# Cross-attention and a quantised feed-forward on one core: half-precision operand pairs with on-chip scales in place of fp32r pairs, P turned by DMA, and a new order of TensorE's unit

## The chip, the core and the metric

The kernel runs on one core of a Trainium2 chip. The metric is the device time of one execution in microseconds. The profile is of one execution, whose first to last instruction is its span.

## The reference

There are 1024 tokens (16 sequences of 64) of width 512. First comes cross-attention with 32 query heads and 8 key/value heads of width 128. Keys and values are made from the context and from the layer-normalised tokens together, so each sequence has 128 keys for its 64 queries. Then comes a feed-forward part whose weights are rounded to three values and whose activations are rounded to 8 bits. Both parts are added to the tokens.

```python
q = (latents @ Wq).reshape(bsz, q_len, HEADS, HEAD_DIM).transpose(0, 2, 1, 3)
k = (kv @ Wk).reshape(bsz, kv_len, KV_HEADS, HEAD_DIM).transpose(0, 2, 1, 3)
v = (kv @ Wv).reshape(bsz, kv_len, KV_HEADS, HEAD_DIM).transpose(0, 2, 1, 3)
q = rms_norm(q, q_norm_w)
k = rms_norm(k, k_norm_w)
scores = jnp.einsum('bhgqd,bhkd->bhgqk', qg, k) * scale
probs = jax.nn.softmax(scores.astype(jnp.float32), axis=-1).astype(q.dtype)
out = jnp.einsum('bhgqk,bhkd->bhgqd', probs, v)
...
x = x + _L0_xattn_ref(_layernorm(x, axis=-1), ctx_4096, Wq, Wk, Wv, Wo, q_norm_w, k_norm_w)
x = x + _L0_ffn_ref(_layernorm(x, axis=-1), w_gate, w_up, w_down)
```

## The kernel before

The attention is cut into 64 **units**: 8 groups (a key/value head with its four query heads) times 8 tiles of 128 tokens (two sequences). Unit n is group n // 8, tile n % 8. Every fp32 operand of a product is held as two parts, high and low, and `parts` makes a product of three matmuls: high by high, high by low, low by high. In the projections, in P by V and in the output product both parts are of type fp32r (4 bytes); in the scores they are fp16 already, since K and Q are normalised to a known size first.

TensorE's unit is written out in `step`: K and V of unit n into bank `b_kv` (24 matmuls of 256 columns), P by V of unit n-3 into `b_ot` (6 of 256), scores of n-2 into `b_s` (12 of 128), Q of n into `b_q` (12 of 512), the output product of n-3 into `b_o` (12 of 512), and the transposition of P of n-2 into `b_pt` (4 of 128, fp32). Each product has one bank.

Around it, for every unit, ScalarE makes high parts (`pt_hi`, `v_hi`, `ot_hi`, weights), sums of squares of K and Q, and the exponentials; VectorE makes the low parts by subtraction, normalises Q and K, takes row maxima, divides P by its sums and adds the output product to `acc`. GpSimd makes powers of -1/2 and the low halves of K and Q (`low_k`, `low_q`). SyncE issues all DMAs: weights, the turning of K (`turn_k`, one DMA_TRANSPOSE) and of Q (`turn_q`, two), and the feed-forward weights. The weights of the next group come in eight pieces of 640 columns, one for each unit: ScalarE's and VectorE's `split_w` turn each into its two parts. The tokens' rows are transposed on TensorE (`transpose_lat`).

Units 0 to 7 and 56 to 63 are written out, and units 8 to 55 run in a loop. From unit 57 on VectorE and ScalarE also round the feed-forward weights, three pieces of 704 columns a unit (`tern`), and the last attention steps are interleaved by hand with the first feed-forward tiles. The rest of the feed-forward part is a pipeline over 8 tiles (`ff_step`).

## Time and profile before

| | us |
|---|---|
| median of three runs | 765.59 (764.41 to 765.7) |
| the profiled execution | 765.98 |
| its span | 764.2 |
| TensorE busy | 740.2 (97%) |
| VectorE busy | 533.2 (70%) |
| ScalarE busy | 465.2 (61%) |
| GpSimd busy | 295.8 (39%) |

What lies around the span of the profiled execution is 765.98 - 764.2 = 1.8 us. A busy share is an average over stages. The stretches used below are bounded by the first K and V matmul of units 0, 8 and 56 and by the end of the last unit, so that each is one stage: start, first group, six groups of the loop, last group, passage to the feed-forward part, feed-forward part. Matmuls overlap in the records (one of 512 columns shows 0.39 us, but the next starts 0.23 us after it), so the pace is read from the starts, not from the durations.

### The profile page before, as it was taken

The page shows a single profiled execution, that of the slowest core. Times are in us where ns is not written, and L with a number is a line of the kernel's source. Part 1 is how long each engine was busy: PE and PEld are TensorE (multiplying, and loading weights), DVE is VectorE, ACT ScalarE, POOL GpSimd, SP SyncE. Part 2 cuts the span into 40 slices and gives each one's busy share as a digit, 9 for nine tenths or more (in the row PEclk, how much of TensorE's full clock was granted, in tenths as well). Part 3 has the DMA queues.
Part 4 walks back from the last instruction along what each step waited for, and adds up shares of the span by engine and source line. Part 5 has one row for each costly group of instructions (what it writes and reads, how often), then busy time and mean ns, then how long its engine had stood idle before and what let it go on. Part 6 is the DMA issues. An engine that isn't in the chain of part 4 may idle for free.

```text
span 764.2 us, 15462 instructions
## 1 busy us (share of the span) xinstructions
PE 740.2 (97%) x5016; PEld 638.0 (83%) x5016; DVE 533.2 (70%) x1151; ACT 465.2 (61%) x1763; POOL 295.8 (39%) x442
## 2 busy tenths in 40 slices
PE   7799999999999999999999999999999999979997
PEld 6689888899998889999888899998889888755663
DVE  6877766666666666666666666666666889967984
ACT  5555565665565656555566565565655677755884
POOL 3654444434443443444344434443443344510200
PEclk9999999999999999999999999999999999989998
DMA  8453344333344433333444333344434355510011
GB/s 292 101 122 83 87 97 94 81 78 87 87 94 94 94 88 74 86 87 89 94 94 94 80 76 87 88 94 94 94 90 117 71 149 154 140 31 1 28 42 42
DMA packets 127667, 70.32 MB, mean 92 GB/s; under 512 B 107024, under 2 KB 113296, under 8 KB 127632
## 3 DMA queue, kind: packets, MB, share of 16 engines
q1 hardware_dynamic: 127632, 69.90, 38.0%
q8 instruction: 17, 0.28, 0.2%
q14 instruction: 18, 0.15, 0.1%
HBM read 42.60 MB, written 2.10 MB: 58 GB/s over the span
## 4 chain that ended last, share of the span: by engine, by line
PE 85%; DVE 6%; ACT 3%; DMA 2%; POOL 2%; issue 1%; SPq 1%; DVEq 0%; POOLq 0%; ACTq 0%
PE b_o L1100 8%; PE b_o L1102 7%; PE b_o L1101 7%; PE b_q L1100 7%; PE b_kv L1100 7%; PE b_kv L1101 7%; PE b_kv L1102 7%; PE b_q L1102 7%; PE b_q L1101 7%; PE b_pt L1152 4%; PE b_o L1264 2%; PE b_ot L1100 2%; PE b_s L1100 2%; PE b_ot L1101 2%; PE b_ot L1102 2%; PE b_s L1102 2%
## 5 line engine op out<-in xcount | busy, mean ns | idle before, releaser
L514 ACT ACTIVATE prob<-b_s,s_neg,wstat 128x128 f32<-128x128 f32 x256 | 113.8, 455 | 64.1 <-DVE s_neg L749 64.1
L1100 PE MATMUL b_kv<-w_parts,kvt_hi 128*128 (+1 forms) x512 | 149.7, 292 | 2.0 <-DVE kvt_lo L725 2.0
L1102 PE MATMUL b_kv<-w_parts,kvt_lo 128*128 (+1 forms) x512 | 144.5, 282 | 0.0
L1101 PE MATMUL b_kv<-w_parts,kvt_hi 128*128 (+1 forms) x512 | 144.4, 282 | 0.0
L418 POOL TENSOR_TENSOR qs<-qn,qs 128x512 f16<-128x512 f32 x64 | 76.9, 1202 | 173.4 <-DVE qs L743 173.4
L747 DVE TENSOR_REDUCE s_max<-b_s 128x4 f32<-128x512 f32 x64 | 44.1, 689 | 94.0 <-PE b_s L1102 94.0
L1100 PE MATMUL b_o<-w_parts,ot_hi 128*128 (+1 forms) x256 | 101.8, 398 | 6.8 <-DVE ot_lo L771 6.5
L1100 PE MATMUL b_q<-w_parts,kvt_hi 128*128 (+1 forms) x256 | 105.3, 411 | 0.2 <-DVE w_parts L697 0.2
L1102 PE MATMUL b_o<-w_parts,ot_lo 128*128 (+1 forms) x256 | 100.8, 394 | 0.0
L1101 PE MATMUL b_o<-w_parts,ot_hi 128*128 (+1 forms) x256 | 100.7, 393 | 0.0
L1102 PE MATMUL b_q<-w_parts,kvt_lo 128*128 (+1 forms) x256 | 100.4, 392 | 0.0
L1101 PE MATMUL b_q<-w_parts,kvt_hi 128*128 (+1 forms) x256 | 100.2, 391 | 0.0
L1100 PEld LDWEIGHTS b_kv<-w_parts,kvt_hi 128*128 128x128 f32 x512 | 97.6, 191 | 2.8 <-issue 1.6
L1101 PEld LDWEIGHTS b_kv<-w_parts,kvt_hi 128*128 128x128 f32 x512 | 97.8, 191 | 0.0
L1102 PEld LDWEIGHTS b_kv<-w_parts,kvt_lo 128*128 128x128 f32 x512 | 97.5, 191 | 0.0
L493 ACT ACTIVATE pt_hi<-b_pt 128x512 fp32r<-128x512 f32 x64 | 38.3, 599 | 94.2 <-PE b_pt L1152 94.2
L413 POOL TENSOR_TENSOR ks<-kn,ks 128x256 f16<-128x256 f32 x64 | 43.2, 675 | 129.2 <-DVE ks L762 129.2
L498 ACT ACTIVATE sq_junk<-b_kv 128x128 bf16<-128x128 f32 x128 | 34.1, 272 | 86.5 <-PE b_kv L1102 86.5
L787 DVE TENSOR_TENSOR acc<-b_o,acc 128x512 f32<-128x512 f32 x64 | 44.1, 690 | 59.7 <-PE b_o L1102 59.7
L543 ACT ACTIVATE sq_junk<-b_q 128x128 bf16<-128x128 f32 x256 | 67.3, 280 | 3.4 <-PE b_q L1102 3.4
L408 POOL TENSOR_TENSOR q_r<-q_v,half 128x4 f32<-128x4 f32 x64 | 65.8, 1029 | 5.0
L1100 PEld LDWEIGHTS b_o<-w_parts,ot_hi 128*128 128x128 f32 x256 | 48.6, 190 | 20.4 <-DVE ot_lo L771 7.9
(139 smaller groups left out, 1825.2 us busy)
## 6 DMA issues: line engine op xcount, KB each, us to landing
raw<-w_attn SPq DMA_DIRECT2D x56, 320.0 KB, 3.4
...
qt<-qs SPq DMA_TRANSPOSE x128, 2.7
...
```

What stands on the lines that cost most here:

```text
L408: pool.tensor_tensor(q_r[:, :], q_v[:, :], half[:, :], ALU.pow).then_inc(q_r_done, 1)
L413: pool.tensor_tensor(ks[:, 1, :], kn[:, :, :].rearrange("p b d -> p (b d)"), ks[:, 0, :], ALU.subtract).then_inc(ks_lo_done, 1)
L418: pool.tensor_tensor(qs[:, 1, :], qn[:, :, :].rearrange("p h d -> p (h d)"), qs[:, 0, :], ALU.subtract).then_inc(qs_lo_done, 1)
L493: act.activation(pt_hi[:, :], b_pt[:, :], ACT.Copy).then_inc(pt_hi_done, 1)
L498: i = act.activation(sq_junk[:, b, :], b_kv[:, 2 * b * HD:(2 * b + 1) * HD], ACT.Square, scale=1.0 / LIFT, accum_out=k_ss[:, b:b + 1])
L514: e = act.activation(prob[:, i, :], b_s[:, i * P:(i + 1) * P], ACT.Exp, bias=s_neg[:, i:i + 1], scale=s_scale, accum_out=p_sum[:, i:i + 1])
L543: i = act.activation(sq_junk[:, 2 + h, :], b_q[:, h * HD:(h + 1) * HD], ACT.Square, scale=1.0 / LIFT, accum_out=q_ss[:, h:h + 1])
L747: dve.tensor_reduce(s_max[:, :], b_s[:, :].rearrange("p (i k) -> p i k", i=4), AX.X, ALU.max).then_inc(max_done, 1)
L787: dve.tensor_tensor(acc[:, at:at + HID], b_o[:, :], acc[:, at:at + HID], ALU.add).then_inc(acc_done, 1)
L1100: pe.matmul(dst, hi, rhi, start=first, stop=False)
L1101: pe.matmul(dst, hi, rlo, start=False, stop=False)
L1102: return pe.matmul(dst, lo, rhi, start=False, stop=last)
```

## The change

1. **fp16 pairs.** Every product of the attention takes fp16 high and low parts. So that they fit, each weight matrix of a group and each context tile gets a power of two as its scale, made on the chip: ScalarE sums squares (`w_squares`, eight pieces a group, and `c_squares`), VectorE casts the sums (`w_sums`), TensorE adds them over partitions by a matmul with ones (`w_stat`), VectorE, GpSimd and VectorE make the scale of it (`w_norms`, `w_power`, `w_scales`), and the constants of the norms and of the output follow (`w_epsilons`, `q_epsilons`, `k_epsilons`, `o_scales`). For groups 1 to 7 this chain runs inside one unit of the group before; for group 0 it stands ahead of the first matmul.
2. **P turned by DMA.** `normalise` casts P to fp16 (`ps`), GpSimd subtracts the low half (`low_p`), and SyncE turns both halves with one DMA_TRANSPOSE (`turn_p`). The transposition on TensorE and the high and low parts of it on ScalarE and VectorE (`high_pt`, `low_pt`) are gone. The normalised tokens are turned by DMA too (`turn_lat`).
3. **Order of the unit.** K and V of n, scores of n-2, output product of n-4 (was n-3), Q of n, P by V of n-3.
4. **Pieces and places.** The weights come as 2 pieces of 512 and 6 of 704 or 672 columns. Their squares are taken in four units of a group and their splits in five (tables `stats_in`, `splits_in`), not one piece in every unit. Group 1's first five splits stand together in unit 7. All 64 units are written out.
5. **Tail.** The last attention steps and the first feed-forward tiles are interleaved in another order.

```diff
@@ tables
+def stats_in(n):
+    g, j = n // TILES + 1, n % TILES
...
+    when = {1: (0, 1, 2), 2: (3, 4, 5), 3: (6, 7)} if g == 2 else {0: (0, 1), 1: (2, 3), 2: (4, 5), 3: (6, 7)}
+def splits_in(n):
+    g, j = n // TILES + 1, n % TILES
...
+    if g == 1:
+        return [(1, i) for i in {7: (0, 1, 2, 3, 4)}.get(j, ())]
+    now = [(g - 1, i) for i in ({0: (5, 6), 1: (7,)} if g == 2 else {0: (6,), 1: (7,)}).get(j, ())]
+    if g < GROUPS:
+        now += [(g, i) for i in {5: (0, 1), 6: (2, 3), 7: (4, 5)}.get(j, ())]
+def chain_in(n):
...
+    if g < GROUPS and j == (6 if g == 1 else 4):
+        return g, 0
@@ SyncE
+            def turn_lat(t):
+                sp.wait_ge(lat_hi_done, t + 1)
+                sp.wait_ge(lat_lo_done, t + 1)
+                sp.dma_start_transpose(lat_rows(t), xs[:, t % 2, :, :].rearrange("p a c -> p (a c)")).then_inc(lat_in[t % 2], 16)
+            def turn_p(n):
+                sp.wait_ge(ps_lo_done, n + 1)
+                need(sp, pv_mm, n - 1)
+                sp.dma_start_transpose(pt[:, n % 2, :, :, :].rearrange("p a i r -> p (a i) r"),
+                                       ps[:, :, :].rearrange("p a c -> p (a c)")).then_inc(pt_in[n % 2], 16)
@@ GpSimd
+            def low_p(n):
+                pool.wait_ge(ps_hi_done, n + 1)
+                pool.tensor_tensor(ps[:, 1, :], prob[:, :, :].rearrange("p i k -> p (i k)"), ps[:, 0, :],
+                                   ALU.subtract).then_inc(ps_lo_done, 1)
@@ ScalarE
+            def w_squares(g, i):
...
+                act.activation(w_junk[:, done % 3, 0:width], w_loaded(g, i), ACT.Square,
+                               accum_out=w_ss[:, i:i + 1]).then_inc(w_sq_done, 1)
-            def high_pt(n):
-                act.wait_ge(pt_mm, n + 1)
-                act.activation(pt_hi[:, :], b_pt[:, :], ACT.Copy).then_inc(pt_hi_done, 1)
@@ VectorE
+            def w_norms(g, part):
+                a, b = mats(g, part)
+                dve.wait_ge(w_stat_mm, chain_no(g, part) + 1)
+                dve.tensor_scalar(w_norm[:, a:b], b_wstat[:, a:b], TOP ** -2, NORM_MIN, ALU.mult, ALU.max).then_inc(w_norm_done, 1)
-            def low_pt(n):
-                dve.wait_ge(pt_hi_done, n + 1)
-                dve.tensor_tensor(pt_lo[:, :], b_pt[:, :], pt_hi[:, :].bitcast(F32), ALU.subtract).then_inc(pt_lo_done, 1)
             def normalise(n):
...
+                dve.wait_ge(pn_done, n + 1)
+                if n >= 1:
+                    dve.wait_ge(pt_in[(n - 1) % 2], 16 * ((n - 1) // 2 + 1))
+                dve.tensor_copy(ps[:, 0, :], prob[:, :, :].rearrange("p i k -> p (i k)")).then_inc(ps_hi_done, 1)
@@ TensorE
+            for n in range(UNITS):
...
+                kv_rows(n)
+                if n >= 2:
+                    scores(n - 2)
+                if chain_in(n):
+                    w_stat(*chain_in(n))
...
+                    out_product(n - 4)
...
+                queries(n)
...
+                if n >= 3:
+                    pv(n - 3)
```

TensorE, a full unit of the first group before (names: `b_kv` K and V, `b_ot` P by V, `b_s` scores, `b_q` Q, `b_o` output product, `b_pt` P transposed). The first row of each product is shown, with its waits.

```order
L1100 MATMUL b_kv<-w_parts,kvt_hi 128x256 [waits v_lo_done,ctx_lo_done,lat_lo_done]
...
L1100 MATMUL b_ot<-pt_hi,v_hi 128x256 [waits pt_lo_done]
...
L1100 MATMUL b_s<-kt,qt 128x128 [waits exp_done,kt_in1,qt_in]
...
L1100 MATMUL b_q<-w_parts,kvt_hi 128x512 [waits qn_done]
...
L1100 MATMUL b_o<-w_parts,ot_hi 128x512 [waits acc_done,ot_lo_done]
...
L1152 MATMUL b_pt<-ident,prob 128x128 [waits pn_done]
```

TensorE, a unit of the third group now (`ws` the weights, `ot` the attention output, `pt` P turned).

```order
L1362 MATMUL b_kv<-ws,kvt 128x256 [waits v_lo_done]
...
L1362 MATMUL b_s<-kt,qt 128x128 [waits exp_done,kt_in1,qt_in]
...
L1362 MATMUL b_o<-ws,ot 128x512 [waits acc_done,ot_lo_done]
...
L1362 MATMUL b_q<-ws,kvt 128x512 [waits qn_done]
...
L1362 MATMUL b_ot<-pt,v_hi 128x4x64 [waits ot_lo_done,pt_in0]
```

P by V moved from behind K and V to the unit's end and waits for a DMA (`pt_in`) where it waited for VectorE. The output product moved ahead of Q, and the transposition is gone.

VectorE, from one unit's output addition to the next before (the loop has the same order).

```order
L731 TENSOR_TENSOR pt_lo<-b_pt,pt_hi 128x512 [waits pt_hi_done]
L737 TENSOR_TENSOR qn<-b_q,q_r 128x512 [waits qs_lo_done,q_r_done]
...
L747 TENSOR_REDUCE s_max<-b_s 128x4 [waits s_mm]
...
L771 TENSOR_TENSOR ot_lo<-b_ot,ot_hi 128x2x4x64 [waits ot_hi_done]
...
L766 TENSOR_TENSOR v_lo<-b_kv,v_hi 128x256
L778 RECIPROCAL p_inv<-p_sum 128x4 [waits exp_done]
L780 TENSOR_TENSOR prob<-prob,p_inv 128x512 [waits inv_done]
...
L697 TENSOR_TENSOR w_parts<-raw,w_parts 128x640
L787 TENSOR_TENSOR acc<-b_o,acc 128x512 [waits o_mm]
```

VectorE, unit 8 now, from its two weight pieces on to the next unit's start.

```order
L857 SCALAR_TENSOR_TENSOR ws<-w_raw,w_s,ws 128x704 [waits w_hi_done]
L857 SCALAR_TENSOR_TENSOR ws<-w_raw,w_s,ws 128x672 [waits w_hi_done]
L967 TENSOR_REDUCE s_max<-b_s 128x4 [waits s_mm]
...
L987 SCALAR_TENSOR_TENSOR v_lo<-b_kv,v_s,v_hi 128x128 x2
L999 RECIPROCAL p_inv<-p_sum 128x4 [waits exp_done]
L1001 SCALAR_TENSOR_TENSOR prob<-prob,p_inv 128x512 [waits inv_done]
L1007 CAST ps<-prob 128x512 [waits pt_in1,pn_done]
L1012 SCALAR_TENSOR_TENSOR acc<-b_o,o_inv,acc 128x512 [waits o_mm,o_inv_done]
L994 SCALAR_TENSOR_TENSOR ot<-b_ot,ot 128x512 [waits ot_hi_done]
L958 TENSOR_TENSOR qn<-b_q,q_r 128x512 [waits qs_lo_done,q_r_done]
```

The row for P's low part is gone from the head of the unit. A cast of P has come in that waits for the DMA of the unit before (`pt_in`), and the two weight pieces stand ahead of the row maximum, where one piece stood behind the division of P.

SyncE, a unit of the third group now, with two weight pieces in it. Before, a unit had no row for P and one weight piece.

```order
L383 DMA_TRANSPOSE pt<-ps 128x8x128 [waits pv_mm,ps_lo_done]
L370 DMA_TRANSPOSE qt<-qs 128x8x64 [waits s_mm,qs_lo_done]
L370 DMA_TRANSPOSE qt<-qs 128x8x64
L348 DMA w_raw<-w_attn 128x704 [waits w_lo_done]
L348 DMA w_raw<-w_attn 128x672 [waits w_lo_done]
L358 DMA abs_raw<-w_ffn 128x352 [waits abs_done]
L377 DMA_TRANSPOSE kt<-ks 128x4x128 [waits s_mm,ks_lo_done]
```

P's turn is issued first in each unit, ahead of Q's two and of K's.

## Rows read from the trace of the kernel before

**Rows 1.** The page: span, busy time by engine, and DMA rate in 40 slices.

```profile
span 764.2 us, 15462 instructions
...
PE 740.2 (97%) x5016; PEld 638.0 (83%) x5016; DVE 533.2 (70%) x1151; ACT 465.2 (61%) x1763; POOL 295.8 (39%) x442
...
GB/s 292 101 122 83 87 97 94 81 78 87 87 94 94 94 88 74 86 87 89 94 94 94 80 76 87 88 94 94 94 90 117 71 149 154 140 31 1 28 42 42
```

**Rows 2.** Busy time by stage: us; PE, PEld, DVE, ACT, POOL; PEclk, DMA share, GB/s.

```profile
583.06:667.20 84.14, 83.63 (x562) 72.69 (x561) 71.50 (x159) 59.23 (x208) 36.37 (x56) 1.00 0.51 131
667.20:702.20 35.00, 28.47 (x178) 20.57 (x176) 24.07 (x57) 20.10 (x42) 3.37 (x9) 0.90 0.13 33
702.20:764.20 62.00, 55.61 (x381) 32.64 (x378) 47.26 (x108) 43.03 (x71) 7.47 (x18) 0.97 0.09 34
91.86:583.06 491.20, 491.20 (x3364) 440.41 (x3362) 320.10 (x673) 290.32 (x1248) 204.97 (x289) 1.00 0.39 88
0.00:9.97 9.97, 7.11 (x42) 6.76 (x43) 4.95 (x12) 4.92 (x7) 1.60 (x12) 1.00 0.78 257
9.97:91.86 81.89, 74.17 (x503) 64.98 (x503) 65.33 (x147) 47.57 (x189) 41.98 (x61) 1.00 0.48 122
```

**Rows 3.** Timeline of TensorE over one loop unit, each product's first matmul: start, us.

```profile
306.76 0.36 PE L1100 MATMUL b_kv<-w_parts,kvt_hi 128*128 x1
...
309.70 0.28 PE L1100 MATMUL b_ot<-pt_hi,v_hi 128*128 128x256 f32 x1
...
310.43 0.23 PE L1100 MATMUL b_s<-kt,qt 128*128 128x128 f16 x1
...
311.08 0.48 PE L1100 MATMUL b_q<-w_parts,kvt_hi 128*128 x1
...
313.91 0.39 PE L1100 MATMUL b_o<-w_parts,ot_hi 128*128 x1
...
316.64 0.60 PE L1152 MATMUL b_pt<-ident,prob 128*128 128x128 f32 x4
316.99 0.36 PE L1100 MATMUL b_kv<-w_parts,kvt_hi 128*128 x1
```

**Rows 4.** Timeline of TensorE in the feed-forward part: a down product and what follows.

```profile
729.55 2.54 PE L1264 MATMUL b_o<-w_tern,hqt 128*128 128x512 bf16 x11
731.92 0.75 PE L1231 MATMUL b_kv<-w_tern,xqt 128*128 128x344 bf16 x4
```

**Rows 5.** VectorE's groups from 300 to 400 us: count, busy us, mean ns, idle before.

```profile
L697 DVE TENSOR_TENSOR w_parts<-raw,w_parts 128x640 f32 x10 | 8.1, 814 | 0.0
...
L731 DVE TENSOR_TENSOR pt_lo<-b_pt,pt_hi 128x512 fp32r<-128x512 f32 x10 | 6.9, 691 | 3.7 <-ACT pt_hi L493 3.7
...
L743 DVE CAST qs<-qn 128x512 f16<-128x512 f32 x9 | 3.8, 427 | 1.1
```

**Rows 6.** ScalarE's and GpSimd's groups from 300 to 400 us.

```profile
L418 POOL TENSOR_TENSOR qs<-qn,qs 128x512 f16<-128x512 f32 x10 | 11.6, 1164 | 28.4 <-DVE qs L743 28.4
...
L468 ACT ACTIVATE w_parts<-raw 128x640 f32 x10 | 7.3, 732 | 0.0
```

**Rows 7.** SyncE's queue in one unit (start, us to issue), and K's time to landing.

```profile
301.12 2.51 SPq L280 DMA_TRANSPOSE qt<-qs  x2
...
304.82 1.19 SPq L287 DMA_TRANSPOSE kt<-ks  x1
...
kt<-ks SPq DMA_TRANSPOSE x64, 3.4
```

**Rows 8.** VectorE's groups in units 58 to 62, the rounding of feed-forward weights.

```profile
L907 DVE TENSOR_SCALAR w_tern<-raw 128x704 bf16<-128x704 f32 x15 | 12.2, 840 | 0.0
L911 DVE TENSOR_SCALAR w_tern<-w_tern 128x704 bf16<-128x704 bf16 x15 | 4.7, 339 | 0.2
```

**Rows 9.** Timeline of TensorE: first K and V matmul of units 0 and 8.

```profile
9.97 0.36 PE L1100 MATMUL b_kv<-w_parts,kvt_hi 128*128 128x256 f32 x1 [1.23 <-DVE kvt_lo L725]
...
91.86 0.36 PE L1100 MATMUL b_kv<-w_parts,kvt_hi 128*128 x1
```

More of the change, by code:

```diff
@@ L319, in _ @@
[L319 to L333 removed]
+            turn_lat(1)
@@ L552, in _ @@
             split_ctx(0)
-            split_lat(0)
+            for t in range(1, 4):
+                c_squares(t)
+            split_lat(1)
             split_w(0, 2)
@@ L1037, in x_work, with scales_of @@
                         x_scale(i, i)
-                    elif stage == 3:
-                        int_x(i, i)
-            for n in range(UNITS - TILES, UNITS):
-                step(n, n % TILES, early=lambda: tern(turns_of(n - 1)[2:]),
-                     mid=sums if n == UNITS - TILES else lambda: tern(turns_of(n)[:2]),
-                     late=lambda: x_work(n))
+            def scales_of(g, part):
+                w_scales(g, part)
+                w_epsilons(g, part)
+                if g:
+                    q_epsilons(g)
+                    k_epsilons(g, 0, TILES)
+                    o_scales(g, 0, TILES)
+                else:
+                    for c in range(2):
+                        c_least(c)
+                    dve.wait_ge(m_inv_done, 2)
+                    o_scales(0, 0, 4)
@@ L1200, in step @@
-                if not peeled or n >= 2:
-                    transpose_p(n - 2)
-            pe.wait_ge(id_done, 1)
-            pe.wait_ge(ones_done, 1)
-            def warm(count):
-                for _ in range(count):
-                    pe.matmul(b_o[:, 0:P], ones[:, :], ones[:, :], start=True, stop=True)
-            warm(10)
-            transpose_lat(0)
-            warm(9)
-            for n in range(TILES):
-                step(n, 0, n)
-            with pe.Fori(1, GROUPS - 1) as g:
-                n0 = g * TILES
-                for j in range(TILES):
-                    step(n0 + j, n0, j)
```

1097 lines of the change are left out of this document (655 added, 442 removed).

## The prediction, made before the changed kernel ran

> **What bounds the kernel now.** I read the page's busy shares first, then busy time by stage, then TensorE's timeline over one unit. The shares already say TensorE: 740.2 of 764.2 us against 533.2 for VectorE [rows 1]. The stages show where that is strict. In the 48 loop units TensorE is busy for all of 491.20 us, 10.23 us a unit, while VectorE has 320.10 (6.67 a unit), ScalarE 290.32 (6.05) and GpSimd 204.97 (4.27) [rows 2]. The reader should see that nothing but the pace of the matmuls sets those units. The other stages are mixed: 9.97 us to the first K and V matmul, 81.89 for the first group, 84.14 for the last, 35.00 for the passage (TensorE busy 28.47, granted clock 0.90 on average, so in part at 1.2 GHz after idling) and 62.00 for the feed-forward part [rows 2]. They sum to the span, and 1.8 us lie around it. The profiled execution, 765.98, stands 0.4 us above the median.
>
> The unit's 10.23 us are read from the starts [rows 3]: K and V 2.94, P by V 0.73, scores 0.65, Q 2.83, output 2.73, transposition of P 0.35. Per matmul that is 0.122 for 256 fp32r columns, 0.23 for 512, 0.054 for 128 fp16 columns.
>
> **What the unit's matmuls cost in fp16.** The trace has two-byte products at two widths: 0.65 / 12 = 0.054 us for 128 columns [rows 3], and the down product of the feed-forward part, 11 matmuls of 512 in 731.92 - 729.55 = 2.37 us, 0.2155 each [rows 4]. A line through both gives 0.108 to 0.109 for 256. The new unit is then K and V 24 x 0.109 = 2.62, scores 0.65, output 12 x 0.2155 = 2.59, Q 2.59, P by V 6 x 0.109 = 0.65: **9.10 us**, 1.13 less. Of this 0.35 is the transposition that goes and the rest a pace that is 5 to 11% better. The far bound is no better pace at all: 10.23 - 0.35 = 9.88. I take 9.10, since both ends of the width are measured in this trace. The Trainium skill, page "TensorE: Matmul & The Clock Gate", section "Back-to-back issue gap", gives 131 ns for 512 columns in a sustained stream of loads and matmuls. The row here shows 0.2155 for just such a stream, so the trace disagrees. By the page Q and output would take 3.1 us instead of 5.2.
>
> **Whether the other engines fit in 9.1 us.** Per unit, on average:
> - VectorE: 6.67, less P's low part 0.69 [rows 5], plus the cast of P 0.43 (as Q's cast of the same shape, rows 5), plus about 0.3 for V's low part in two instructions and the small scale instructions. That is 6.7, 74%. A unit with two weight pieces has 1376 columns where 640 took 0.81 [rows 5], 0.9 more: 7.6. I lay it out in order: low part of the output from 1.3 us after the unit's start, Q normalised and cast 2.3 to 3.4, two pieces to 5.2, row maximum to 6.1, K and V to 7.7, P divided and cast 8.2 to 9.5, addition to 10.2. The next unit's first row is ready 10.4 after this start. So it fits, with 0.2 us to spare. The next K and V product needs V's low part at 9.1 and has it at 7.7.
> - ScalarE: 6.05, less P's high part 0.6, plus squares of 640 columns on average, priced as the split of as many, 0.73 and 0.2 for reading the sum [rows 6], plus 0.2 for V in two: 6.6, 72%.
> - GpSimd: 4.27 plus `low_p`, 1.16 as Q's low half [rows 6]: 5.4.
> - SyncE: Q's two turns take 2.51 us to issue, K's one 1.19 for 128 by 512 elements [rows 7]. P's is 128 by 1024, so I take 2.4. With loads of about 1.0 to 1.6 the unit needs 7.1 to 7.7 of 9.1.
>
> **P's new path.** Q of unit n-1 ends 8.5 us into its unit. ScalarE's squares, GpSimd's two powers and `low_p` of n-3 follow in line, to 12.5. P's turn is issued 12.5 to 14.9 and lands, with K's 3.4 us [rows 7] scaled up by the longer issue to 4.5, at 17, which is 7.9 in unit n. P by V of n-3 needs it at 8.45. That is 0.5 us of slack on TensorE's side. On VectorE's side the cast of P of n-2 waits for the same landing, and the addition, the next low part and Q's normalisation are queued behind it; the cast is due at 7.9 to 9, so it also just fits. What keeps a landing that is 1 us late cheap is that the output product of n-3 comes only 3.3 us into the next unit.
> The gain of a whole P chain in the background costs nothing on the path while these slacks hold. If that cover is gone, each us of delay beyond the 0.5 is a us per unit.
> The Trainium skill, page "GPSIMD Engine Reference", section "Key points", says that GpSimd contends with VectorE instructions that have two SBUF inputs. More of these run now (weight pieces, P), which speaks against the change. No row here separates this; the durations above were taken beside such instructions already.
>
> **Start.** The first K and V product waited for two weight pieces and their split and began at 9.97 [rows 9]. Now a piece must be squared, summed, scaled, then split, and ScalarE squares five pieces first; that alone gives about 14. The tokens' turn is issued behind 3.4 MB of loads, which at 292 GB/s [rows 1] take 11.7 us from about 2.4. I take 16.5 for the first product. The tile turns (2.4 us of SyncE each) and loads then lie between Q's and K's turns, 7 to 10.7 us of SyncE a unit, so units 1 to 6 take 7 to 10 us, with less TensorE work in the early ones. By the queue's order unit 7 begins at about 77.5. In unit 7 VectorE has five pieces after P, 3168 columns, 4 us, so the product of unit 8 waits for pieces to 88.4 and unit 8 itself takes 9.9. Unit 8 thus starts at **88** against 91.86 [rows 9]. I keep 84 to 95.
>
> **Loop units.** 9.9 + 47 x 9.12 = 438.6 against 491.2, **minus 52.6**. They are written out now. The written-out units before the loop ran without a gap as well.
>
> **Last group.** Three pieces of rounding a unit cost VectorE 3 x (0.84 + 0.34) = 3.5 us [rows 8]. With 6.7 less the split 0.8 this makes 9.4 plus waits: VectorE binds here. I take 10.0 for seven units and 9.3 for the first, 79.3 against 84.1, **minus 4.8**.
>
> **Passage.** TensorE's own work from the end of unit 63 is about 24 us. The chain of the last unit (Q's turn, scores, exponentials, P's turn, P by V, output) I lay out at 23.5, and the rounding of the last pieces lies between. Bounds 26 and 36; I take 31, **minus 4**. The feed-forward part is the same code: 62.
>
> **Sum.** 88.4 + 438.6 + 79.3 + 31 + 62 = 699.3, and 1.8 around it: **701 us**, 8.4% less than the median.
>
> **Rivals.**
> 1. *The neighbours of TensorE stall it in the heavy units* (two squares and a split, two splits, the scale chain with its waits on three engines). VectorE's 0.2 us of spare room and P's 0.5 speak for it, the 26% of mean idle time against. At 1.2 us in three units of each group it is 6 x 3 x 1.2 = 22: 723.
> 2. *Start and end are shorter*: the first group at the matmuls' pace (84 instead of 88.4), the last at 9.4 a unit, the passage at 26. That is 4 + 5 + 5 less: 687.
> 3. *fp16 gives no better pace in the projections.* Units of 9.88 in 56 units: 701 + 56 x 0.78 = 745. Against it: both two-byte rows.
> 4. *Slower: SyncE's queue binds.* Its other work is about 4.7 us a unit. If P's turn takes more than about 5.7 us to issue, the unit is longer than before. At 6 us it is 10.7 x 56, so 701 + 56 x 1.6 = 790. Only K's 1.19 for half the size stands against it, but the shape is one that this trace does not show.
> 5. *Wide fp16 matmuls run faster than the down product*, so that TensorE is no longer the bound. Then the busiest line of the others is: heavy VectorE units at 7.6 plus their waits, SyncE at 7.7, together about 8.5 a unit, 701 - 56 x 0.6 = 667. The down product [rows 4] speaks plainly against. This is where the page's rule named above would lead.
>
> **How the numbers follow.** My forecast (688 to 714) has 0.60, rival 1 (714 to 735) 0.19, rival 2 (680 to 688) 0.12, rival 3 0.04, rival 4 0.03, rival 5 0.01, the rest 0.01. To leave out no more than 2 in 10 I take 685 to 727. A measurement of this kernel can tell about 0.2% from no change. Faster by more than that: 0.96; within it 0.01; slower 0.03.
>
> **What would show it.** In the new profile K and V matmuls of 256 columns should start 0.109 apart and those of 512 0.2155; loop units should be 9.1 us from start to start with TensorE busy throughout; P's turn should take about 2.4 us of SyncE and land before P by V; the wait of P's cast for its DMA should be small; unit 8 should start near 88; units 57 to 63 should show TensorE waiting for VectorE. I am wrong if the loop units are above 9.4, if P by V waits for the DMA, or if unit 8 starts after 95.

## The result, and the profile after

| | before | after |
|---|---|---|
| time, median (range) | 765.64 (764.41 to 766.54), 4 runs | 728.61 (727.53 to 729.77), 4 runs |
| ratio | | 0.952, 95% interval 0.949 to 0.954 |
| profiled execution, its span | 765.98, 764.2 | 729.77, 728.0 |

The kernel is 37 us faster, where 64.6 were forecast (701, range 685 to 727). The page of the changed kernel, next to [rows 1]:

```profile
span 728.0 us, 15050 instructions
...
PE 674.1 (93%) x4767; PEld 431.7 (59%) x4774; DVE 592.9 (81%) x1331; ACT 502.6 (69%) x1916; POOL 408.1 (56%) x539
...
PEclk7898998999999999999999999999999999989999
```

TensorE lost 66 us of busy time and is no longer at 97%. The granted clock (the row PEclk, tenths of full speed) has low places in the first slices and one near the end. Busy time by stage, the columns as in [rows 2] (length; PE, PEld, DVE, ACT, POOL; PEclk, DMA share, GB/s):

```profile
15.44:102.53 87.09, 68.76 (x452) 43.00 (x452) 71.88 (x192) 59.09 (x227) 57.87 (x86) 0.91 0.65 137
102.53:137.26 34.73, 30.75 (x199) 18.87 (x200) 24.36 (x49) 20.30 (x85) 17.64 (x20) 0.90 0.70 144
137.26:549.32 412.06, 411.85 (x3014) 268.82 (x3012) 341.14 (x721) 289.60 (x1255) 262.49 (x321) 1.00 0.64 124
549.32:630.40 81.08, 75.13 (x532) 47.28 (x529) 72.08 (x167) 55.61 (x206) 48.85 (x64) 1.00 0.71 159
630.40:667.06 36.66, 28.23 (x179) 15.85 (x178) 28.34 (x63) 24.45 (x54) 7.79 (x11) 0.91 0.33 63
667.06:728.00 60.94, 53.22 (x370) 32.20 (x377) 47.35 (x110) 43.07 (x71) 7.92 (x20) 1.00 0.09 35
```

The rows are the first group, units 8 to 10, units 11 to 55, the last group, the passage, the feed-forward part. Against the forecast:

| stage | before | forecast | after | off by |
|---|---|---|---|---|
| to unit 8 | 91.86 | 88.4 | 102.53 | +14.1 |
| units 8 to 10 | | 28.1 | 34.73 | +6.6 |
| units 11 to 55 | | 410.4 | 412.06 | +1.7 |
| last group | 84.14 | 79.3 | 81.08 | +1.8 |
| passage | 35.00 | 31 | 36.66 | +5.7 |
| feed-forward | 62.00 | 62 | 60.94 | -1.1 |

(The forecast's 438.6 for 48 units is 9.9 + 47 x 9.12; it is split here.) But for rounding the last column sums to 28.7 us, 728.0 less 699.3, all that was missed. In the first row the first product itself came early, at 15.44 where 16.5 was forecast; the seven units behind it took 75.22 us and not 61, and unit 7 took 11.87 and not 10.9. One loop unit, as in [rows 3]: each product's first matmul (for K and V the second too), start and modelled duration in us.

```profile
338.53 0.27 PE L1362 MATMUL b_kv<-ws,kvt 128*128 128x256 f16 x1
338.64 0.27 PE L1363 MATMUL b_kv<-ws,kvt 128*128 128x256 f16 x1
...
341.15 0.22 PE L1362 MATMUL b_s<-kt,qt 128*128 128x128 f16 x1
...
341.82 0.38 PE L1362 MATMUL b_o<-ws,ot 128*128 128x512 f16 x1
...
344.41 0.38 PE L1362 MATMUL b_q<-ws,kvt 128*128 128x512 f16 x1
...
347.00 0.27 PE L1362 MATMUL b_ot<-pt,v_hi 128*128 128x256 f16 x1
...
347.66 0.27 PE L1362 MATMUL b_kv<-ws,kvt 128*128 128x256 f16 x1
```

K and V 2.62, scores 0.67, output 2.59, Q 2.59, P by V 0.66: 9.13, with 0.109 between matmuls of 256 columns. This part came as worked out. SyncE's queue in a loop unit (start, us to issue) answers [rows 7]:

```profile
396.86 1.23 SPq L383 DMA_TRANSPOSE pt<-ps  x1
398.99 2.51 SPq L370 DMA_TRANSPOSE qt<-qs  x2
...
403.17 1.19 SPq L377 DMA_TRANSPOSE kt<-ks  x1
```

P's turn (L383) takes 1.23 us to issue for 128 by 1024 elements, K's 1.19 for half of that. I had scaled it to 2.4. This unit begins at 393.46, so the turn is issued 3.4 us into it; with the median 3.1 us from issue to landing it lands at 6.5, and P by V needs it at 8.5.

**Where the first group's time went.** From unit 0 to unit 8 the kernel took 87.09 us, more than the 81.89 before [rows 2]: TensorE's busy time fell from 74.17 to 68.76, but VectorE's rose from 65.33 to 71.88 and GpSimd's from 41.98 to 57.87. The timelines of GpSimd and of VectorE in unit 3 (start, us; in brackets the idle time before and its releaser):

```profile
47.61 0.70 POOL L488 TENSOR_TENSOR c_pow<-c_norm,half 128x2 f32<-128x2 f32 x1 [3.39 <-DVE c_norm L930]
...
48.56 1.01 POOL L529 TENSOR_TENSOR q_r<-q_v,half 128x4 f32<-128x4 f32 x1
...
51.75 1.15 POOL L544 TENSOR_TENSOR ps<-prob,ps 128x512 f16<-128x512 f32 x1
52.86 1.15 POOL L539 TENSOR_TENSOR qs<-qn,qs 128x512 f16<-128x512 f32 x1
53.97 0.19 POOL L519 TENSOR_TENSOR k_v<-k_ss,k_eps 128x2 f32<-128x2 f32 x1
54.24 0.70 POOL L521 TENSOR_TENSOR k_r<-k_v,half 128x2 f32<-128x2 f32 x1
```
```profile
49.60 0.69 DVE L958 TENSOR_TENSOR qn<-b_q,q_r 128x512 f32<-128x512 f32 x1 [0.42 <-POOL q_r L529]
...
55.04 0.61 DVE L976 SCALAR_TENSOR_TENSOR kn<-b_kv,k_r,wrow 128x128 f32<-128x128 f32 x2 [2.11 <-POOL k_r L521]
```
```profile
50.35 0.39 PE L1362 MATMUL b_q<-ws,kvt 128*128 128x512 f16 x1 [2.76 <-DVE qn L958]
```

GpSimd works from 47.61 to 54.94 without a gap, in its written order: the context tiles' power, Q's power, the low halves of tokens, P and Q, and last K's power, for which VectorE idles 2.11 us. Ahead of that GpSimd itself had waited 3.39 for VectorE, which stood at two weight pieces until 47.38. Q's power comes late by that, so TensorE waits 2.76 us before Q, until VectorE has normalised the last one (`qn`, third fence). P's low half stands behind it too; its turn lands 12.2 us into the unit, and TensorE waits 3.20 for it at 56.31. In other profiles of the same code it lands at 12.1 to 12.2 as well, but TensorE makes Q in part at the half clock, so that only 1.5 to 1.8 us of waiting show. In the next unit VectorE is busy for 11.34 of 11.64 us.

**Units 8 to 10.** SyncE's queue, and TensorE's wait in unit 9:

```profile
111.77 2.48 SPq L348 DMA_DIRECT2D w_raw<-w_attn  x5
...
114.83 1.73 SPq L377 DMA_TRANSPOSE kt<-ks  x1
116.65 1.65 SPq L383 DMA_TRANSPOSE pt<-ps  x1
118.39 4.78 SPq L370 DMA_TRANSPOSE qt<-qs  x2
```
```profile
123.74 0.39 PE L1362 MATMUL b_ot<-pt,v_hi 128*128 128x256 f16 x1 [2.76 <-DMA pt<-ps]
```

Unit 7 splits five pieces, so SyncE loads five for group 2 at once, 1.6 MB, and P's turn then needs 7.0 us to land (3.1 in a loop unit). The granted clock is 0.90 of full speed over these three units: after the wait TensorE ran for some us at 1.2 GHz, the lower of its two levels.

**Passage.** TensorE's timeline:

```profile
631.58 0.22 PE L1362 MATMUL b_s<-kt,qt 128*128 128x128 f16 x1
...
636.45 0.61 PE L1362 MATMUL b_o<-ws,ot 128*128 128x512 f16 x1 [4.03 <-DVE ot L994]
636.85 0.63 PE L1363 MATMUL b_o<-ws,ot 128*128 128x512 f16 x1
```

The output product of unit 60 waits 4.03 us for the low part of its input, then its matmuls start up to 0.43 apart instead of 0.2155, the slower of the two clock levels: 5.1 us for 2.6.

### The profile page after: what moved, and what is told of

The parts are those of the page before. It is cut to its first block, busy times and chain, and to the rows that moved or that the text cites. A ratio compares the mean times of both kernels' runs of the same rounds, so it can differ in the third digit from the quotient of the medians.

```text
span 728.0 us, 15050 instructions
## 1 busy us (share of the span) xinstructions
PE 674.1 (93%) x4767; PEld 431.7 (59%) x4774; DVE 592.9 (81%) x1331; ACT 502.6 (69%) x1916; POOL 408.1 (56%) x539
## 4 chain that ended last, share of the span: by engine, by line
PE 58%; DVE 17%; ACT 7%; POOL 7%; issue 5%; DMA 4%; SPq 2%; DVEq 0%; POOLq 0%; ACTq 0%
PE b_kv L1362 5%; PE b_kv L1363 5%; PE b_kv L1364 5%; PE b_o L1362 5%; PE b_q L1364 5%; PE b_o L1364 5%; PE b_q L1362 5%; PE b_o L1363 5%; PE b_q L1363 5%; ACT prob L662 3%; DVE ws L857 2%; PE b_o L1522 2%; DMA abs_raw<-w_ffn 2%; PE b_up L1489 2%; POOL qs L539 1%
## 5 line engine op out<-in xcount | busy, mean ns | idle before, releaser
L1362 PE MATMUL b_kv<-ws,kvt 128*128 128x256 f16 x512 | 143.5, 280 | 11.0 <-DVE v_lo L987 4.9
L1363 PE MATMUL b_kv<-ws,kvt 128*128 128x256 f16 x512 | 143.3, 280 | 0.0
L1364 PE MATMUL b_kv<-ws,kvt 128*128 128x256 f16 x512 | 143.2, 280 | 0.0
L539 POOL TENSOR_TENSOR qs<-qn,qs 128x512 f16<-128x512 f32 x64 | 94.4, 1475 | 32.0 <-DVE qs L963 31.9
L1362 PE MATMUL b_o<-ws,ot 128*128 128x512 f16 x256 | 98.1, 383 | 9.3 <-DVE ot L994 9.0
L1362 PE MATMUL b_q<-ws,kvt 128*128 128x512 f16 x256 | 97.3, 380 | 3.1 <-DVE qn L958 3.1
L1364 PE MATMUL b_o<-ws,ot 128*128 128x512 f16 x256 | 98.0, 383 | 0.0
L1363 PE MATMUL b_o<-ws,ot 128*128 128x512 f16 x256 | 98.0, 383 | 0.0
L1363 PE MATMUL b_q<-ws,kvt 128*128 128x512 f16 x256 | 97.1, 379 | 0.0
L1364 PE MATMUL b_q<-ws,kvt 128*128 128x512 f16 x256 | 97.0, 379 | 0.0
L544 POOL TENSOR_TENSOR ps<-prob,ps 128x512 f16<-128x512 f32 x64 | 75.2, 1175 | 11.5 <-DVE ps L1007 11.5
L976 DVE SCALAR_TENSOR_TENSOR kn<-b_kv,k_r,wrow 128x128 f32<-128x128 f32 x128 | 39.2, 347 | 45.4 <-POOL k_r L521 37.6
L857 DVE SCALAR_TENSOR_TENSOR ws<-w_raw,w_s,ws 128x672 f16<-128x672 f32 (+2 forms) x64 | 71.7, 1149 | 4.0 <-ACT ws L606 3.9
L527 POOL TENSOR_TENSOR q_v<-q_ss,q_eps 128x4 f32<-128x4 f32 x64 | 16.6, 259 | 88.5 <-ACT sq_junk L669 88.5
L1362 PEld LDWEIGHTS b_kv<-ws,kvt 128*128 128x128 f16 x512 | 51.4, 100 | 22.1 <-DVE v_lo L987 6.0
L994 DVE SCALAR_TENSOR_TENSOR ot<-b_ot,ot 128x512 f16<-128x512 f32 x64 | 43.8, 684 | 18.5 <-ACT ot L656 18.4
L1364 PEld LDWEIGHTS b_kv<-ws,kvt 128*128 128x128 f16 x512 | 51.5, 101 | 7.2
L1363 PEld LDWEIGHTS b_kv<-ws,kvt 128*128 128x128 f16 x512 | 51.4, 100 | 7.0
```

What stands on the lines that cost most here:

```text
L539: pool.tensor_tensor(qs[:, 1, :], qn[:, :, :].rearrange("p h d -> p (h d)"), qs[:, 0, :], ALU.subtract).then_inc(qs_lo_done, 1)
L544: pool.tensor_tensor(ps[:, 1, :], prob[:, :, :].rearrange("p i k -> p (i k)"), ps[:, 0, :], ALU.subtract).then_inc(ps_lo_done, 1)
L857: dve.scalar_tensor_tensor(out=w_piece(g, True, i), in0=w_loaded(g, i), scalar=scale_of(i), in1=w_piece(g, False, i), op0=ALU.mult, op1=AL ...
L976: dve.scalar_tensor_tensor(out=kn[:, b, :], in0=b_kv[:, 2 * b * HD:(2 * b + 1) * HD], scalar=k_r[:, b:b + 1], in1=wrow[:, :], op0=ALU.mult ...
L994: dve.scalar_tensor_tensor(out=ot[:, 1, :], in0=b_ot[:, :], scalar=1.0 / TOP, in1=ot[:, 0, :], op0=ALU.mult, op1=ALU.subtract).then_inc(ot ...
L1362: pe.matmul(dst, hi, rhi, start=first, stop=False)
```

## The experiments

All are edits of the changed kernel, or that kernel again. Starts of K and V products (us from the span's start) and the end of the span, from one profiled execution each:

| kernel | unit 4 | unit 8 | unit 11 | unit 56 | span | time |
|---|---|---|---|---|---|---|
| after, first profile | 57.56 | 102.53 | 137.26 | 549.32 | 728.0 | 728.61 (4 runs) |
| after, again | 57.75 | 103.80 | 137.15 | 549.33 | 727.9 | 728.67 (5 runs) |
| filled gaps | 56.85 | 102.02 | 133.33 | 545.47 | 723.3 | 725.14 |
| tokens' low half twice | 60.25 | 106.97 | 139.12 | 551.08 | 729.4 | 731.22 |
| context's low part twice | 58.72 | 106.28 | 141.79 | 554.00 | 731.1 | 732.89 |
| more turns on SyncE | 59.59 | 102.70 | 135.43 | 547.27 | 725.7 | 727.50 |
| Q's power first | 55.62 | 102.05 | 132.82 | 545.35 | 723.6 | 725.38 |
| loads spread | 56.27 | 102.35 | 131.99 | 544.18 | 721.1 | 722.92 |
| tail reordered | 56.15 | 102.25 | 135.14 | 547.15 | 722.4 | 724.23 |
| no low halves | 55.55 | 97.59 | 128.32 | 540.00 | 708.9 | 710.71 |
| four matmuls fewer | 57.58 | 102.62 | 135.17 | 531.97 | 709.8 | 711.63 |
| P by V in its old place | 62.91 | 130.33 | 177.94 | 881.05 | 1099.7 | 1101.47 |
| three edits together | 55.40 | 101.26 | 130.99 | 543.12 | 719.7 | 721.84 (5 runs) |

Where a number of runs is not given, it is one. The kernel before, run beside them, took between 763.17 and 771.3, so a single time of this table says less than the starts do. And the starts scatter too:

- First group. Four of these profiles have its code unedited (the changed kernel twice, loads spread, tail reordered). They start unit 4 between 56.15 and 57.75 and unit 8 between 102.25 and 103.80, so a shift of less than 1.5 us says nothing.
- Units 8 to 10. Seven profiles leave the code of these units unedited (the changed kernel twice, both lines lengthened, more turns, Q's power first, tail reordered). They take 30.8 to 35.5 us.
- From the start of unit 63 to the start of the feed-forward part (667.06 in the first profile), eight profiles with this code unedited take 44.5 to 47.0 us.

**1. SyncE's queue in the first group** (the step of the prediction).

```diff
@@ SyncE, units 1 to 7
             for n in range(UNITS):
+                if 1 <= n < TILES:
...
+                    for j in range(2):
+                        sp.dma_start_transpose(res[:, 1, 64 * j:64 * j + 64].bitcast(BF16), ones_bf[:, :]).then_inc(junk_in, 16)
                 if n >= 3:
                     turn_p(n - 3)
```

> SyncE issues two more transpositions (128 by 128 constants into unused memory) at the head of its work for each of units 1 to 7; the result is unchanged. If an issue costs 1.2 us whatever the size (P's and K's do: 1.23 and 1.19), this is about 17 us more in SyncE's queue by unit 7. Theory A, the prediction's (SyncE's queue sets the units of the first group): unit 8 starts 10 to 17 us later than 102.5 (or 103.8 in the second run). Rival B (VectorE's and GpSimd's lines set them, and SyncE mostly waits for their rows): 0 to 5 us later. If a small transposition costs less than 0.5 us to issue, the shift says little.

Unit 8 starts at 102.70, no later than without. SyncE's queue of this kernel in one unit (`kvt` the tokens' turn, 128 by 1024; `res` the two added ones):

```profile
62.75 1.23 SPq L363 DMA_TRANSPOSE kvt<-xs  x1
64.02 2.58 SPq L417 DMA_TRANSPOSE res<-ones_bf  x2
66.65 1.31 SPq L383 DMA_TRANSPOSE pt<-ps  x1
```

A turn of 128 by 128 costs 1.29 us to issue, as much as one of 128 by 1024. So some 18 us went into the queue and none came out at unit 8. P by V did wait longer in single units (4.88 us in unit 3, 2.23 in unit 5), and unit 4 starts at 59.59, 1.8 us or more late, but that was made up. The length of the queue is not what sets this group; the step is refuted, and rival B holds.

**2. VectorE's and GpSimd's lines.** Each gets extra work whose result nothing reads.

```diff
@@ VectorE, context's low part twice
+                for b, (src, hi) in enumerate(zip(ctx_loaded(t), ctx_rows(False, t))):
...
+                    dve.scalar_tensor_tensor(out=junk, in0=src, scalar=c_s[:, t:t + 1], in1=hi,
+                                             op0=ALU.mult, op1=ALU.subtract)
@@ GpSimd, tokens' low half twice
+                pool.tensor_tensor(res[:, 1, t % 2 * 256:t % 2 * 256 + 256].bitcast(F16), xn[:, t % 2, :], xs[:, t % 2, 0, :], ALU.subtract)
                 pool.tensor_tensor(xs[:, t % 2, 1, :], xn[:, t % 2, :], xs[:, t % 2, 0, :], ALU.subtract).then_inc(lat_lo_done, 1)
```

> VectorE computes the low part of every context tile twice, the first time into memory that is unused then: 0.9 us or more in each of units 0 to 6, some 7 to 8 us by unit 7. The loop is untouched. The double work on GpSimd (7 instructions of 1.16 us) moved unit 8 by 4.4 us. Theory A (VectorE's line is the one that sets the first group, GpSimd's only in some units): unit 8 starts 5 to 9 us later than 102.5. Rival B (GpSimd's line is the one; VectorE has room): 0 to 3 us later. Rival C (SyncE's queue, as predicted): 0 to 1 us.

> GpSimd computes the low half of the normalised tokens twice (the second time into memory that is unused then): one more instruction of about 1.16 us in each of the units in which it is done, some 7 us by unit 5. Theory A (GpSimd's line, which holds the powers for Q and K behind this work, is on the path in most units of the first group): unit 8 starts 5 to 8 us later. Rival B (only VectorE's amount of work counts; GpSimd is busy for 58 of 87 us): 0 to 2 us later.

Busy time from unit 0 to unit 8, first the VectorE edit, then the GpSimd edit:

```profile
16.32:106.28 89.96, 70.75 (x451) 43.41 (x450) 78.20 (x206) 58.92 (x227) 59.03 (x86) 0.89 0.61 128
```
```profile
16.37:106.97 90.60, 69.13 (x452) 43.07 (x451) 73.84 (x192) 58.76 (x227) 66.27 (x93) 0.91 0.61 129
```

VectorE has 6.3 us more work than in the changed kernel, and unit 8 starts 2.5 to 4.0 us later than in the four unedited profiles; GpSimd has 8.4 more, and unit 8 starts 3.2 to 4.7 later. Rival C, the queue, is out again. Measured against the first profile both lie between their theories; against the second the VectorE edit falls into its rival's range. Each line is on the path for some half of what is put on it. The two can't be told apart cleanly: GpSimd's seven extra subtractions made VectorE busy for 2.0 us more more as well (73.84 against 71.88), as GpSimd slows it in experiment 7 too., since the two slow each other (experiment 7). ScalarE's share was not measured.

**3. The half clock.** The filler goes between products of units 0 to 10.

```diff
@@ TensorE
+            def fill(count):
+                for _ in range(count):
+                    pe.matmul(b_up[:, 1, 0:P], ones_bf[:, :], ones_bf[:, :], start=True, stop=True)
```

> Idle gaps of TensorE in units 0 to 10 are filled with small bf16 matmuls (ones by ones, into a bank that the attention does not use), so that the granted clock stays up. The result of the kernel is the same. Theory A (the half clock in the first ten units costs real time: the trace has about 27 us of it, and unit 4's K and V product took 4.8 us in place of 2.6): unit 11 starts 8 to 12 us earlier than 137.3, in all about 718. Rival B (VectorE's and GpSimd's chains set the first group, and TensorE would wait for them at either clock): less than 3 us, about 727.

The same stretch of the changed kernel and of this one:

```profile
15.50:102.40 86.90, 68.69 (x451) 42.94 (x450) 71.72 (x191) 58.90 (x227) 57.74 (x86) 0.91 0.65 136
```
```profile
15.50:102.40 86.90, 77.19 (x691) 54.61 (x692) 72.44 (x195) 59.22 (x227) 58.73 (x87) 0.97 0.66 137
```

The granted clock rose from 0.91 to 0.97, and unit 8 starts 0.5 us earlier, which is nothing. In the first group TensorE waits at either clock; theory A is wrong there. The filler stands in TensorE's own order, so where a gap was shorter than its filler it may have cost something: the test doesn't exclude a small gain. Behind unit 8 P by V's wait is filled, and units 8 to 10 run at full clock and take 31.3 us instead of 34.7. What that clock is worth is told under 4.

**4. Group 2's loads.**

```diff
@@ SyncE
+                    if TILES <= n <= TILES + 2:
+                        for i in ((0, 1, 2), (3, 4, 5), (6, 7))[n - TILES]:
+                            load_w(2, i)
+                    else:
```

> The eight weight pieces of group 2 are loaded 3, 3 and 2 in units 8, 9 and 10 instead of 5, 2 and 1. Nothing else changes. Theory A (in unit 9 P by V waited 2.8 us, because five pieces of 1.6 MB were issued ahead of P's turn, and TensorE then ran at half clock for 6.8 us): unit 11 starts 4 to 7 us earlier than 137.3, about 723 in all. Rival B (the squares of the pieces and the scale chain, not the transfers, are late there): the wait only moves, within 1.5 us of 728.

```profile
102.35:131.99 29.64, 28.08 (x198) 17.65 (x199) 23.69 (x47) 20.27 (x85) 17.68 (x21) 1.00 0.72 143
```

P's turn is issued in 1.23 us instead of 1.65, P by V of unit 9 doesn't wait, the clock stays at full speed, and units 8 to 10 take 29.64: 5.1 less than in the first profile of the changed kernel, 3.7 less than in its second (33.35). The three edits together (10) take 29.73. The cause of the 6.6 us is the burst of loads ahead of P's turn, with the half clock that may follow. The seven profiles that keep the burst all wait 2.3 to 3.3 us for P, and sort by their clock in these units:

| granted clock, units 8 to 10 | profiles | us |
|---|---|---|
| 1.00, loads spread | loads spread, three edits | 29.6, 29.7 |
| 1.00 | Q's power first | 30.8 |
| 0.95 | second profile, tail, more turns, GpSimd's line | 32.2 to 33.4 |
| 0.90 | first profile, VectorE's line | 34.7, 35.5 |

So by these rows the wait itself costs 1.1 us (one profile), and a fall of the clock behind it up to 4 or 5 more, in some executions and not in others.

**5. An order on GpSimd.**

```diff
@@ GpSimd
+                if n == 2:
+                    q_power(n)
                 if n in CTX_UNITS:
                     c_power(CTX_UNITS.index(n) + 2)
```

> On GpSimd the power for Q of unit 2 stands ahead of the power for the next context tiles, which waits for VectorE. The work is the same. Theory A (order on the in-line engines is what holds units 2 to 4: Q's power of unit 2 came 4 us after its squares were done, and GpSimd then had 6.6 us without a break in which K's power of unit 4 stood last): unit 4 starts 1 to 3 us earlier than 57.6, and unit 8 1 to 3 us earlier than 102.5. Rival B (VectorE's amount of work is the bound, so that an order gains nothing): within 0.5 us at unit 8.

Unit 4 starts 1.9 us earlier than in the first profile, but only 0.5 to 2.1 earlier than in the four with the same code. Unit 3 itself is shorter by more than they scatter: P by V starts 10.6 us into it, without a wait, where P landed only at 12.1 to 12.2, and the unit takes 11.83 us against 12.77 to 13.42 (11.83 again in the three edits together). At unit 8 nothing is left: 102.05 against 102.25 to 103.80. Unit 4 takes 14.25 us, with a wait of 3.2 us for VectorE's cast of the context's sums. That wait is no effect of the edit: in three of the four unedited profiles it is 2.8 to 2.9 us and the unit takes 13.9 to 14.0. So the order costs about 1 us in unit 3, and the next wait, on the same pair of engines, takes it up. Unit 11 is 4.4 us earlier than in the first profile because the clock stayed at full speed in units 8 to 10 (table above), not by the edit.

**6. The passage.** The low part of unit 60 and Q of unit 63 go ahead of the row maximum and of the second tile's statistics on VectorE, and the high part ahead of a ternary piece on ScalarE.

```diff
@@ VectorE, after unit 63
-            row_max(UNITS - 2)
             low_ot(UNITS - 4)
             norm_q(UNITS - 1)
+            row_max(UNITS - 2)
             tern(turns_of(UNITS - 1)[2:])
+            x_work(UNITS - 1)
             normalise(UNITS - 2)
@@ ScalarE
                 squares_q(n)
+                if n == UNITS - 1:
+                    high_ot(UNITS - 4)
                 tern(turns_of(n)[2:3])
...
             copy_xqt(0, 0)
-            high_ot(UNITS - 4)
```

> After unit 63 VectorE makes the low part of unit 60's attention output and normalises Q of unit 63 ahead of the row maximum of unit 62 and of the statistics of the second feed-forward tile, and ScalarE makes the high part of unit 60 ahead of the rounding of a ternary piece and the copy of the turned tokens. The work is the same. Theory A (in the passage the output product waited 4.0 us for this low part, then ran at half clock for 5.1 us where 2.6 is its time, and the last unit's chain starts from Q's normalisation): the passage takes 32 to 34 us in place of 36.7, in all 725 to 727. Rival B (the rounded gate pieces or the feed-forward products are due next, so the wait only moves): within 1 us of 728.6.

```profile
631.78 0.39 PE L1365 MATMUL b_o<-ws,ot 128*128 128x512 f16 x1 [1.54 <-DVE ot L995]
```

The wait falls from 4.03 to 1.54, and in this profile the product runs at full speed. The same edit in the three edits together has the same wait and then runs most of the product at the half clock:

```profile
627.39 0.61 PE L1371 MATMUL b_o<-ws,ot 128*128 128x512 f16 x1 [1.55 <-DVE ot L1001]
```

From the start of unit 63 to the start of the feed-forward part, both take 43.7 us, where the changed kernel's two profiles took 47.0 and 45.6 and the shortest of the eight unedited ones 44.5. So the order is worth 2.0 to 3.4 us against the changed kernel. To the span's end it is 104.5 us against 108.0 and 108.3, and 106.2 in the combination. A part of what is left is scatter of the feed-forward part, which took 60.9 us in most profiles and up to 62.6, with a granted clock of 0.97 and not 1.00 there. The rest of the 5.6 us by which this span is shorter was there at unit 11 already.

**7. GpSimd beside VectorE.** The low halves of P and Q are computed for 8 columns only; the rest of them is zero.

```diff
@@ GpSimd (P; Q in the same way)
-                pool.tensor_tensor(ps[:, 1, :], prob[:, :, :].rearrange("p i k -> p (i k)"), ps[:, 0, :],
+                pool.tensor_tensor(ps[:, 1, 0:8], prob[:, 0, 0:8], ps[:, 0, 0:8],
                                    ALU.subtract).then_inc(ps_lo_done, 1)
```

> GpSimd's low halves of P and of Q are left out but for 8 columns (the rest stays zero), so both lose their correction; 1.1 and 1.1 to 1.5 us of GpSimd a unit are gone, nothing else. Theory A (these run beside VectorE's weight pieces and casts and slow them): the loop's pieces of 672 columns take 0.90 to 0.95 us in place of 1.15, Q's cast 0.43 in place of 0.65, VectorE's busy time in the loop falls by 20 to 30 us; the loop itself keeps 9.12 a unit, since TensorE sets it, and the first group is 3 to 6 us shorter, the last 2 to 4. Rival B (the durations differ for another cause, such as the transfers beside them): all these durations stay within 3%.

VectorE's groups (count, busy us, mean ns), of the changed kernel in units 11 to 55, and of this one from 137 to 549 us, most of the same stretch; then this kernel's units 11 to 55 as a whole:

```profile
L963 DVE CAST qs<-qn 128x512 f16<-128x512 f32 x45 | 29.1, 646 | 1.5
L857 DVE SCALAR_TENSOR_TENSOR ws<-w_raw,w_s,ws 128x672 f16<-128x672 f32 x22 | 25.4, 1154 | 0.0
L969 DVE TENSOR_SCALAR s_neg<-s_max,wstat 128x4 f32<-128x4 f32 x45 | 16.8, 374 | 1.6
```
```profile
L859 DVE SCALAR_TENSOR_TENSOR ws<-w_raw,w_s,ws 128x672 f16<-128x672 f32 x23 | 21.0, 914 | 0.8 <-ACT ws L608 0.8
L965 DVE CAST qs<-qn 128x512 f16<-128x512 f32 x45 | 19.2, 427 | 1.5
L971 DVE TENSOR_SCALAR s_neg<-s_max,wstat 128x4 f32<-128x4 f32 x45 | 10.3, 229 | 1.6
```
```profile
128.32:540.00 411.68, 411.68 (x3014) 268.92 (x3012) 316.19 (x726) 290.09 (x1257) 170.73 (x321) 1.00 0.64 125
```

Theory A holds: every duration is in its range, and only the last units gain more than its 2 to 4 us. GpSimd's halves cost VectorE 25 us in these 45 units (341.14 to 316.19), though they add no instruction to it. The Trainium skill, page "GPSIMD Engine Reference", section "Key points", names the kinds that contend: two SBUF inputs, or a two-port mode. The weight piece, with two inputs from SBUF, went from 914 without them to 1154 ns with them, as the page has it. Q's cast and the small scaling of the row maxima (`s_neg`), with one tile from SBUF each, slowed too; no row shows in which mode they run. `qn`, whose main input is in PSUM, runs beside P's low half, and neither slowed (692 ns in both kernels; P's low half 1160 ns). The loop's length stays: 411.68 for 45 units against 412.06, since TensorE sets it. Where VectorE and GpSimd set the pace it counts: unit 8 starts 4.7 to 6.2 us earlier than in the four unedited profiles, and units 56 to 62 take 64.8 instead of 70.7. There GpSimd's own shorter line and the faster VectorE work together; this run doesn't part them.

**8. How near the next bound is.** Q lacks the product of the tokens' low part with the weights' high part.

```diff
@@ TensorE
-                    i = parts(b_q[:, :], lat_cols(False, k, t), lat_cols(True, k, t),
...
+                    pe.matmul(b_q[:, :], lat_cols(False, k, t), w_cols(g, False, c, HPG * HD), start=k == 0, stop=False)
+                    i = pe.matmul(b_q[:, :], lat_cols(False, k, t), w_cols(g, True, c, HPG * HD), start=False, stop=k == KC - 1)
```

> Leaves out 4 of Q's 12 matmuls of 512 columns in every unit (low part of the tokens by high part of the weights), so Q lacks that correction. TensorE's unit is then 9.12 - 0.86 = 8.26 us. Theory A (only TensorE sets the loop units, and the others would fit a shorter one): units of 8.3 on average from 11 to 56, 37 to 39 us less in the loop. Rival B (VectorE, busy 83% of the loop, binds in the units with two weight pieces or a scale chain, as my rival 1 had it near 9.1): 8.5 to 8.9 a unit, 12 to 28 us less in the loop, and waits for VectorE or for P's transfer appear.

TensorE's waits in units 11 to 55 of this kernel (us in total, times, longest):

```profile
PE b_kv L1362 <- DVE v_lo L987: 18.2, 18, 1.5
PE b_ot L1362 <- DMA pt<-ps: 0.2, 1, 0.2
```

The 45 units take 396.8 us, 8.82 each, 15.3 us less where TensorE lost 38.7 us of work. Light units take 8.26 to 8.6; those behind the paired pieces wait for V's low part (units 22 to 24 take 9.32, 9.39 and 9.87). Rival B holds. As I read it, at 9.12 VectorE's lag in the heavy units was just covered by its slack in the light ones.

**9. P by V in its old place.**

```diff
@@ TensorE
                 kv_rows(n)
+                if n >= 3:
+                    pv(n - 3)
...
-                if n >= 3:
-                    pv(n - 3)
```

> P by V of unit n-3 stands right behind K and V of n again, its old place; the rest of the new order stays. Theory A (P's landing, about 6.5 us into each unit, sets the place: the new order is what pays for turning P by DMA): P by V waits about 4 us in every unit, units of 13.2, in all about 950. Rival B (the landing would move up with the earlier rest of the chain, since Q's squares and powers stand ahead of P's low half only by order): units of 10 to 11, in all 790 to 830.

Windows of one unit, one of the longer ones (16.38 us): K and V, then until P by V starts, then the rest.

```profile
410.59:413.21 2.62, 2.62 (x25) 2.25 (x23) 0.69 (x1) 2.42 (x12) 1.12 (x2) 1.00 0.18 36
413.21:417.53 4.32, 0.17 (x2) 0.00 (x1) 1.34 (x2) 2.23 (x10) 3.21 (x5) 0.91 0.32 61
417.53:426.97 9.44, 9.44 (x42) 4.98 (x43) 4.29 (x11) 1.87 (x8) 0.67 (x1) 0.68 0.45 99
```

P lands 6.9 us into the unit, as theory A has it, and P by V waits 4.16 us, 4.24 on average of all 45 units. But units take 15.6 us (703.1 for 45), not 13.2. Here the granted clock is 0.68 of full speed behind the wait, and the rest of the unit takes 9.44 us where it is 6.5 at full clock; over all 45 units it is 9.12 + 4.24 = 13.4 from the wait and 2.3 from the clock. The kernel is 44% slower than before. Only in the new place does P's turn by DMA pay.

**10. Three edits together** (4, 5 and 6), with the changed kernel again on the same chip.

> Three edits of the changed kernel together: group 2's loads spread over units 8 to 10, Q's power of unit 2 ahead of the context's on GpSimd, and the order of VectorE and ScalarE at the passage. Alone, in one run each, they gave 722.9, 725.4 and 724.2 against 728.6, of which some is the clock's luck in units 9 and 10. If the gains add (P's wait and the half clock behind it 5, passage 3.4, first group 0.5): about 719 to 720. If the loads and the power only removed the same unlucky half clock twice: 721 to 723. The result of the kernel is the same.

> The changed kernel once more, beside the combination on the same chip. By every theory its ratio to the kernel before is 0.952 again (0.949 to 0.954).

721.84 (721.35 to 724.3, 5 runs), ratio 0.941, interval 0.937 to 0.945; the changed kernel 728.67 (724.88 to 730.07, 5 runs), ratio 0.948, interval 0.944 to 0.953. The intervals overlap slightly, since the kernel before spread from 764.07 to 770.9 in these rounds, but all five times of the combination lie below all five of the other. The medians are 6.8 us apart, in the range of the second expectation (721 to 723) and not of the first, in which the gains add: alone they were 5.7, 3.2 and 4.4, 13.3 in all, each one run against the first median. What they shared is the scatter of the clock, behind unit 9 and in the feed-forward part. Read from the stages, the loads give 3.7 to 5.1 us, the passage 2.0 to 3.4, and Q's power nothing that can be told.

## Why the prediction was off

- **Pace and unit: right.** Two-byte matmuls of 256 columns start 0.109 apart and of 512 0.216; a unit is 9.12 to 9.13. Rivals 3 and 5 are out by the trace. The 1.7 us beyond 45 x 9.12 are mostly the six units with a scale chain, 0.18 us longer each, and one unit, 41, of 9.50.
- **"P's turn 2.4 us": wrong, without cost.** It takes 1.23 to issue, and 3.1 us to land and not 4.5. Rival 4 could not come.
- **P's slack: right, and larger.** The turn was issued 3.4 us into the unit as laid out and landed at 6.5 and not 7.9, so P by V had 2 us and not 0.5. The cast of P waited 0.3 us for the transfer in units 11 to 55, P by V never, and with P by V in its old place the whole gain and more is gone.
- **The neighbours: right in direction.** TensorE never stops in the loop, so rival 1 didn't come as I placed it. VectorE is at 83% and not 74%. That is some 36 us in units 11 to 55, of which 25 are GpSimd's two low halves slowing its pieces, Q's cast and the scaling of the row maxima. I had held the rule on contention against the change and then put no price on it. Here it is hidden in the loop, and it is part of the first and last groups' time.
- **"By the queue's order unit 7 begins at about 77.5" is the step that failed.** It began at 90.66, and unit 8 at 102.53, beyond the 95 that I had named as a sign of being wrong. I laid the first group out along SyncE's queue, which can take 18 us more without effect on unit 8. The experiments put much of the path on VectorE and GpSimd: adding 6.3 us to one or 8.4 to the other delays unit 8 by 2.5 to 4.0 and 3.2 to 4.7, and taking GpSimd's two low halves off brings it 4.7 to 6.2 forward. With VectorE busy for 71.88 and GpSimd for 57.87 of 87.09 us, I had put both at no price in units 0 to 6. +14.1 us.
- **"Unit 8 takes 9.9", and 9.12 from there: right for unit 8 (9.80), wrong for units 9 and 10 (13.75 and 11.18).** The five pieces of unit 7 have 3072 columns and not 3168; VectorE took 3.92 us for them, as forecast. I followed the splits of five pieces to VectorE but not the five loads that they release on SyncE, ahead of P's turn. Spread out, they take 29.64: 5.1 us of the 6.6 are gone, and 3.7 of what the second profile lost. Some 4 us of the 6.6 are the clock, which the term for these units left out.
- **Passage 31: it took 36.66.** I summed chains without their order on VectorE and ScalarE. Order alone gives back 2.0 to 3.4 us. The last group, which I gave to VectorE, was right within 2 us.

What stays open: how the first group's time divides among single instructions and orders (the one order that was changed gained nothing at unit 8), what ScalarE has in it, and why the clock falls after some waits of 2 to 3 us and not after others.
